# Audio tower on one core: the gating product and the end of the step size leave VectorE, and the looped bodies are written out

## The chip, the cores and the metric

One Trainium2 chip, one of its cores. The time of a run is the device time of the whole kernel in microseconds; the median of three runs counts.

## The reference

64 sequences of 256 samples with 128 features are cut into 31 overlapping patches each (16 samples, step 8), embedded to 192 numbers and normed; then comes a selective state-space block with a residual, then a routed feed-forward with three experts, of which each sequence takes one. Cut to the part in which the change lies:

```python
xn = layernorm(layernorm(h)) * ln_w + ln_b
zxbcdt = xn @ W_in                            # z, xBC, dt_raw
xBC = silu(conv4(xBC) + conv_b)               # causal convolution, 4 taps
dt = softplus(dt_raw + dt_bias)               # 6 heads
decay = exp(dt * -exp(A_log))
h_t = h_{t-1} * decay_t + (dt_t * x_t) outer B_t
y_t = h_t @ C_t + D * x_t
g = y * silu(z)                               # the gating product
g = g * rsqrt(mean(g * g) + eps) * rms_w
out = g @ W_out + x
```

## The kernel before

Stage one works in eight groups (`NG`) of eight sequences, each group two tiles of 124 rows (31 patches of four sequences, tile `j` 0 and 1). It is a software pipeline written out by hand for every engine: `body(g)` holds the embedding of group g, the norms, projections, convolution and step size of group g-1, the state mixing, gating and output projection of group g-2, and the last norm of group g-3. A body runs from g = 0 to 10; with `live` the parts that have no group fall away. Engines meet by semaphores only: each step counts one up, and whoever needs it waits for a number. So the order of work on an engine is that of the code, and a late step holds up everything behind it on its engine. `bodies` writes the first three or four bodies and the last ones out and runs those between in a hardware loop (bodies 4 to 6 on TensorE and VectorE, 3 to 6 on the others). Stage two (routing and the experts, 18 tiles of four sequences) follows, after everything of stage one has gone to DRAM as `hid`.

The steps of this change, in their order in body g:

- TensorE: `prepare` of g-2 (scores L1466, the matmul with `deceye` L1473, six transposes L1480), the embedding of the first tile (L1401, L1403), norms turned (L1419), `blend` (L1494), the step-size input (L1430), then the second tile's embedding in four pieces with the projections (L1455) between them, `average`, and `emit` (output projection L1521, sums of squares L1526). `emit` waits for the gating and for all three gates of group g-1 (`a_z`), since it writes the bank `bP[0]`, which the third chunk of z was in.
- VectorE: `gating_y` writes y + D x to `gated` (L1175). `convolve` does three steps for each of four chunks (L1245), and `softplus` puts one small step on 12 columns behind each of them: 2 + u, its reciprocal, a series in s = u / (2 + u), the maximum with 0, then `dt`; behind the convolution stand `dtA` = dt * rate and its clamp (L1230, L1233), in the gaps of the second tile's embedding (L1085, L1087, statistics L1089, L1092). `gating_z` (L1184) multiplies `gated` by `zs` = silu(z) between the statistics of the first tile. `average` (L1163) is the copy of the means at the end; `prepare` of the next body waits for it.
- ScalarE: |dt_raw + bias| and its exponential u (L968, L971), copies of the projections (L978, L980), silu of the chunks (L991), the gates silu(z) (`gate`, L997), the square for the norm (L1010), the decay `dec` (L1018).
- GpSimd: roots and factors of the norms (L808 to L845), half of `mix` (L869), the low parts of one expert piece (`split_experts`, L851 and L854, in bodies 2 to 6 and 8), `dteye` (L899), the root of the second tile (L808, L809), `deceye` (L907).

`zs` and `gated` exist once: the first gate of group g-1 waits until the product of group g-2 has read `zs`.

## Time and profile before

| | |
|---|---|
| three runs, us | 416.44, 415.56, 413.69; median 415.56 |
| span of the profiled execution, us | 415.6 (that of a median run) |
| busy, us and share of the span | PE 334.2 (80%), PEld 313.9 (76%), DVE 260.9 (63%), POOL 192.6 (46%), ACT 173.1 (42%) |
| bodies 2 to 7 | 61.08 to 239.22 us |
| bodies 8 to 10, without an embedding | 239.22 to some 292 us, at a granted clock of 0.5 for most of it |
| stage two's tiles | from some 304 us |

The profile's busy time of an engine counts an instruction from its start to its end, also where it only stands still; idle time in front of an instruction has the name of what ended it. A granted clock of 1.00 is 2.4 GHz, 0.50 is 1.2 GHz. Times in a timeline are from the span's start.

### The profile page before, as it was taken

The page shows a single profiled execution, that of the slowest core. Times are in us where ns is not written, and L with a number is a line of the kernel's source. Part 1 is how long each engine was busy: PE and PEld are TensorE (multiplying, and loading weights), DVE is VectorE, ACT ScalarE, POOL GpSimd, SP SyncE. Part 2 cuts the span into 40 slices and gives each one's busy share as a digit, 9 for nine tenths or more (in the row PEclk, how much of TensorE's full clock was granted, in tenths as well). Part 3 has the DMA queues.
Part 4 walks back from the last instruction along what each step waited for, and adds up shares of the span by engine and source line. Part 5 has one row for each costly group of instructions (what it writes and reads, how often), then busy time and mean ns, then how long its engine had stood idle before and what let it go on. Part 6 is the DMA issues. An engine that isn't in the chain of part 4 may idle for free.

```text
span 415.6 us, 8178 instructions
## 1 busy us (share of the span) xinstructions
PE 334.2 (80%) x2236; PEld 313.9 (76%) x2237; DVE 260.9 (63%) x776; ACT 173.1 (42%) x373; POOL 192.6 (46%) x353
## 2 busy tenths in 40 slices
PE   3829879969979969969979979963308999899991
PEld 3829769959969959959969959953208988888981
DVE  0634678877977977977976877162514655566542
ACT  1611575644653653654553736210004444344430
POOL 2005354554654653663663481131055466666543
PEclk9968998978979979979969955556557999999998
DMA  8633050050050050040020000000011111111100
GB/s 227 150 103 101 3 164 3 6 160 1 25 159 5 24 158 4 21 158 4 20 58 7 20 4 24 0 9 11 18 46 29 30 38 35 34 31 30 26 16 22
DMA packets 16617, 20.62 MB, mean 50 GB/s; under 512 B 7047, under 2 KB 12821, under 8 KB 16397
## 3 DMA queue, kind: packets, MB, share of 16 engines
q1 hardware_dynamic: 12556, 17.15, 13.9%
q0 software_dynamic: 4032, 3.12, 3.2%
q8 instruction: 14, 0.23, 0.2%
q14 instruction: 15, 0.11, 0.1%
HBM read 16.83 MB, written 3.25 MB: 48 GB/s over the span
## 4 chain that ended last, share of the span: by engine, by line
PE 39%; DVE 17%; issue 14%; POOL 12%; DMA 9%; SPq 5%; ACT 2%; POOLq 1%; DVEq 1%; ACTq 0%
PE bank L1403 8%; DMA hid<-hrow 5%; DVE acc L1245 5%; PE bank L613 4%; PE bank L1401 3%; PE bank L1455 3%; PE bank L643 3%; PE bank L1473 3%; PE bank L1494 2%; POOL rows L426 2%; SPq L716 2%; DMA rows<-hid,idg 2%; PE bank L1480 2%; PE bank L1430 2%; POOL rs L833 2%
## 5 line engine op out<-in xcount | busy, mean ns | idle before, releaser
L1403 PE MATMUL bank<-WT,xTh 128*124 128x384 f32 x256 | 87.4, 396 | 0.1
L1401 PE MATMUL bank<-WT,xTl 128*124 128x192 f32 x240 | 65.4, 273 | 0.0
L1245 DVE SCALAR_TENSOR_TENSOR acc<-taps,cw,acc 128x240 f32<-128x240 f32 (+2 forms) x96 | 52.4, 545 | 5.9 <-ACT acc L980 5.9
L1403 PEld LDWEIGHTS bank<-WT,xTh 128*124 128x124 f32 x256 | 53.6, 209 | 0.3 <-issue 0.3
L1401 PEld LDWEIGHTS bank<-WT,xTl 128*124 128x124 f32 x240 | 50.8, 212 | 0.0
L643 PE MATMUL bank<-W2s,hTh 128*124 x108 | 34.2, 365 | 6.9 <-DVE hTl L577 6.7
L1455 PE MATMUL bank<-xnh,WIh 96*128 96x248 f32 x112 | 33.3, 298 | 0.0
L1455 PE MATMUL bank<-xnl,WIh 96*128 96x248 f32 x112 | 33.0, 295 | 0.0
L1455 PE MATMUL bank<-xnh,WIl 96*128 96x248 f32 x112 | 33.0, 295 | 0.0
L426 POOL DMA_INDIRECT rows<-hid,idg x18 | 25.8, 1432 | 12.3 <-issue 12.3
L437 POOL DMA_INDIRECT out<-res,ids x18 | 24.6, 1366 | 13.6 <-issue 13.6
L472 ACT ACTIVATE hTh<-bank 128x372 fp32r<-128x372 f32 x36 | 15.3, 478 | 33.7 <-PE bank L656 33.7
L613 PE MATMUL bank<-W1h,bTh 96*124 x72 | 28.0, 389 | 0.4 <-issue 0.4
L643 PEld LDWEIGHTS bank<-W2s,hTh 128*124 128x124 f32 x108 | 19.9, 185 | 10.4 <-issue 10.2
L1385 PE MATMUL bank<-ident,xraw 128*128 128x128 f32 x128 | 19.0, 295 | 9.1 <-DVE xTl L1065 9.1
L457 ACT ACTIVATE hg<-bank 124x384 f32<-124x384 f32 x36 | 17.7, 490 | 20.0 <-PE bank L613 20.0
L567 DVE TENSOR_SCALAR bb<-rows 124x192 f32<-124x192 f32 x18 | 8.5, 472 | 27.3 <-DMA rows<-hid,idg 27.2
L613 PE MATMUL bank<-W1h,bTl 96*124 x72 | 25.0, 347 | 0.0
L613 PE MATMUL bank<-W1l,bTh 96*124 x72 | 24.9, 346 | 0.0
L636 PE MATMUL bank<-W2s,hTl 128*124 x108 | 24.6, 255 | 0.0
L1385 PEld LDWEIGHTS bank<-ident,xraw 128*128 128x128 f32 x128 | 15.8, 155 | 10.8 <-DMA xraw<-in_x 7.9
L1455 PEld LDWEIGHTS bank<-xnl,WIh 96*128 96x128 f32 x112 | 23.2, 207 | 0.0
(194 smaller groups left out, 888.2 us busy)
## 6 DMA issues: line engine op xcount, KB each, us to landing
xraw<-in_x SPq DMA_DIRECT2D x16, 512.0 KB, 5.3
w1raw<-in_L_ffn_W SPq DMA_DIRECT2D x6, 288.0 KB
w2raw<-in_L_ffn_W SPq DMA_DIRECT2D x6, 288.0 KB, 3.5
wtraw<-in_L_tok_W SPq DMA_DIRECT2D x2, 768.0 KB, 7.0
hid<-hrow SPq DMA_DIRECT2D x16, 94.0 KB
wiraw<-in_L_attn_W_in SPq DMA_DIRECT2D x1, 676.5 KB, 11.4
CT<-BC SPq DMA_DIRECT2D x8, 62.0 KB, 4.0
woraw<-in_L_attn_W_out SPq DMA_DIRECT2D x1, 288.0 KB
```

The lines of the kernel that those rows point to most:

```text
L426: gp.indirect_dma_start(out=rows[:, p, :], out_offset=None, in_=hid, in_offset=bass.IndirectOffsetOnAxis(ap=idg[:, p:p + 1], axis=0), boun ...
L437: gp.indirect_dma_start(out=out_rows, out_offset=bass.IndirectOffsetOnAxis(ap=ids[:, p:p + 1], axis=0), in_=res[:, p, :], in_offset=None, ...
L457: ac.activation(hg[:, par, f * FH:(f + 1) * FH], eU[f][0:T, 0:FH], ACT.Gelu)\
L472: ac.activation(hTh[:, p, f * HT:(f + 1) * HT], eH[f][:, 0:HT], ACT.Copy)\
L613: last = te.matmul(eU[f][0:T, 0:FH], a[0:k, par, c * T:(c + 1) * T], b[0:k, w], start=(n == 0), stop=(n == 5))
L636: te.matmul(eD[p][0:T, DM:2 * DM], hTl[:, p, c * T:(c + 1) * T], W2s[:, ds(e_down * FC + c, 1), 0:DM].rearrange("p a d -> p (a d)"), start ...
L643: last = te.matmul(eD[p][0:T, 0:2 * DM], hTh[:, p, c * T:(c + 1) * T], W2s[:, ds(e_down * FC + c, 1), :].rearrange("p a d -> p (a d)"), st ...
L1245: st.did(ve.scalar_tensor_tensor(a[:, :, back * SB:T], p[:, :, 0:T - back * SB], cw[:, i, TAPS - 1 - back:TAPS - back], a[:, :, back * SB: ...
L1385: last = te.transpose(bT[h][:, r * 128:(r + 1) * 128], xraw[:, j, (4 * h + r) * F:(4 * h + r + 1) * F], ident[:, :])
L1401: te.matmul(bE[0:T, DM:2 * DM], lo[:, t % ST, w], WT[:, t, 0:DM], start=False, stop=False, skip_group_check=True)
L1403: last = te.matmul(bE[0:T, 0:2 * DM], hi[:, t % ST, w], WT[:, t, :], start=(t == 0), stop=(t == PL - 1), skip_group_check=True)
L1455: last = te.matmul(bIn[i][:, 0:T2], w[:, c, col:col + 128], a[:, c, :], start=(n == 0), stop=(n == 5))
```

## The change

The gating product is done by GpSimd, in body g behind the skip factors of the first tile and ahead of `split_experts`; a new semaphore `p_gate` tells that it is done, and the first gate, the square and `emit` wait for it. dt * rate and the clamp are done by GpSimd too, ahead of `dteye`. Of the softplus steps 2 + u and the maximum with 0 are done by ScalarE, behind its exponential; the rest moves up by one place, so that `dt` is ready one convolution step before the last. `bodies` has no loop any more: all eleven bodies are written out. The constant `two` is a new tile, with one memset.

```diff
@@ -351,7 +353,9 @@
         LNP, LNP_RS0, LNP_H0, LNP_RS1, LNP_SKIP = 10, 2, 4, 7, 10
-        SP, SP_DT = 15, 13
+        SP, SP_DT = 11, 11
+        PDT, PDT_RATE, PDT_EYE = 4, 2, 3
+        ADT = 5
         OV, OV_MS, OV_STAT = 10, 1, 8
...
@@ -670,13 +674,9 @@
-        def bodies(eng, body, first, end, last):
-            for g in range(first):
-                body(g)
-            with eng.Fori(first, end) as g:
-                body(g)
-            for g in range(end, last + 1):
+        def bodies(body, last):
+            for g in range(last + 1):
                 body(g)
...
@@ -887,14 +887,26 @@
+                if live(g - 2):
+                    u = g - 2
+                    pool.wait_ge(v_gate, NC * u + NC)
+                    pool.wait_ge(a_z, NC * u + NC)
+                    gp.tensor_tensor(gated[:, :, :], gated[:, :, :], zs[:, :, :], ALU.mult).then_inc(p_gate, 1)
                 if not isinstance(g, int) or 2 <= g < NG - 1:
                     split_experts(g - 2)
                 elif g == NG:
                     split_experts(PIECES - 1)
                 if live(g - 1):
                     q = g - 1
-                    st = Steps(pool, p_dt, 2, q)
+                    st = Steps(pool, p_dt, PDT, q)
                     pool.wait_ge(v_sp, SP * q + SP_DT)
+                    need(pool, a_dt, ADT * q)
+                    if q == 0:
+                        pool.wait_ge(v_wo, NC + 1)
+                    st.then(gp.tensor_tensor(dtA[:, :, :], dt[:, :].rearrange("p (u h) -> p u h", u=2),
+                                             rate[:, :].unsqueeze(1).broadcast_to((T, 2, H)), ALU.mult))
+                    st.did(gp.tensor_scalar(dtA[:, :, :], dtA[:, :, :], DECAY_MAX / RATE_UNIT, None, ALU.min))
                     need(pool, v_mix, 4 * (q - 1) + 3)
@@ -902,12 +914,12 @@
                 if live(g - 1):
-                    pool.wait_ge(a_dt, 3 * q + 3)
+                    pool.wait_ge(a_dt, ADT * q + ADT)
                     need(pool, t_sd, 4 * (q - 1) + 2)
                     st.did(gp.tensor_tensor(deceye[:, :, :],
                                             eye[:, :].unsqueeze(1).broadcast_to((T, 2 * H, NP)),
                                             dec[:, :].unsqueeze(2).broadcast_to((T, 2 * H, NP)), ALU.mult))
-            bodies(pool, body, 3, NG - 1, NG + 2)
+            bodies(body, NG + 2)
             stage_two_pool(pool)
@@ -967,8 +979,12 @@
                       .then_inc(a_dt, 1)
-                    act.wait_ge(a_dt, 3 * q + 1)
+                    act.wait_ge(a_dt, ADT * q + 1)
                     ac.activation(dtw[:, 1, :], dtw[:, 0, :], ACT.Exp, scale=-1.0).then_inc(a_dt, 1)
+                    act.wait_ge(a_dt, ADT * q + 2)
+                    ac.activation(dtw[:, 2, :], dtw[:, 1, :], ACT.Identity, bias=two[:, :]).then_inc(a_dt, 1)
+                    ac.activation(dtw[:, 8, :], dtv[:, :, :].rearrange("p u h -> p (u h)"), ACT.Relu)\
+                      .then_inc(a_dt, 1)
@@ -987,13 +1003,13 @@
                             need(act, t_sd, 4 * q)
-                            need(act, v_gate, 4 * (q - 1) + 3)
+                            need(act, v_gate, NC * q)
                         ac.activation(BC[:, :] if i == 0 else xs[:, i - 1, :], acc[:, i, :], ACT.Silu)\
                           .then_inc(a_si, 1)
                     def gate(i):
                         act.wait_ge(t_in, NCH * q + CH + i + 1)
-                        need(act, v_gate, 4 * q)
+                        need(act, p_gate, q)
                         ac.activation(zs[:, i, :], bIn[CH + i][:, 0:T2], ACT.Silu).then_inc(a_z, 1)
@@ -1005,7 +1021,7 @@
                     u = g - 2
-                    act.wait_ge(v_gate, 4 * u + 4)
+                    act.wait_ge(p_gate, u + 1)
                     need(act, t_out, u)
@@ -1013,8 +1029,7 @@
                     silu(3)
-                    act.wait_ge(v_sp, SP * q + SP)
-                    need(act, p_dt, 2 * q)
+                    act.wait_ge(p_dt, PDT * q + PDT_RATE)
                     ac.activation(dec[:, :], dtA[:, :, :].rearrange("p u h -> p (u h)"), ACT.Exp,
...
@@ -1175,19 +1190,10 @@
-            def gating_z(u):
-                st = Steps(dve, v_gate, 4, u)
-                st.n = NC
-                st.settle()
-                dve.wait_ge(a_z, NC * u + NC)
-                st.did(ve.tensor_tensor(gated[:, :, :], gated[:, :, :], zs[:, :, :], ALU.mult))
             def step_sizes(q):
                 dve.wait_ge(t_dt, q + 1)
-                need(dve, a_dt, 3 * q)
-                need(dve, v_sp, SP * q)
+                need(dve, a_dt, ADT * q)
                 ve.tensor_tensor(dtv[:, :, :],
@@ -1202,13 +1208,12 @@
                 if n == 0:
-                    dve.wait_ge(a_dt, 3 * q + 2)
-                    st.did(ve.tensor_scalar(w, u, 2.0, None, ALU.add))
+                    dve.wait_ge(a_dt, ADT * q + 3)
+                    st.did(ve.reciprocal(rc, w))
                     return
                 st.settle()
-                if n == 1:
-                    st.did(ve.reciprocal(rc, w))
-                elif n == 2:
+                n += 1
+                if n == 2:
                     st.did(ve.tensor_tensor(s, u, rc, ALU.mult))
@@ -1218,19 +1223,11 @@
                     st.did(ve.scalar_tensor_tensor(lp, p, 1.0, s, ALU.add, ALU.mult))
-                elif n == 5 + terms:
-                    st.did(ve.tensor_scalar(rl, dtv[:, :, :].rearrange("p u h -> p (u h)"), 0.0, None,
-                                            ALU.max))
-                elif n == 6 + terms:
-                    need(dve, p_dt, 2 * (q - 1) + 1)
+                else:
+                    dve.wait_ge(a_dt, ADT * q + 4)
+                    need(dve, p_dt, PDT * (q - 1) + 3)
                     st.did(ve.scalar_tensor_tensor(dt[:, :], lp, 2.0, rl, ALU.mult, ALU.add))
                     assert st.n == SP_DT
-                elif n == 7 + terms:
-                    st.did(ve.tensor_tensor(dtA[:, :, :], dt[:, :].rearrange("p (u h) -> p u h", u=2),
-                                            rate[:, :].unsqueeze(1).broadcast_to((T, 2, H)), ALU.mult))
-                else:
-                    st.did(ve.tensor_scalar(dtA[:, :, :], dtA[:, :, :], DECAY_MAX / RATE_UNIT, None, ALU.min))
@@ -1245,7 +1242,8 @@
                         a[:, :, back * SB:T], ALU.mult, ALU.add))
-                    softplus(q, 3 * i + back - 1)
+                    if 3 * i + back - 1 < SP:
+                        softplus(q, 3 * i + back - 1)
@@ -1324,8 +1322,6 @@
                     statistics_b(g, 0, 0)
-                if live(g - 2):
-                    gating_z(g - 2)
                 if live(g):
@@ -1336,8 +1332,6 @@
                 for step in range(4):
-                    if live(g - 1) and 3 * CH + step < SP:
-                        softplus(g - 1, 3 * CH + step)
                     if live(g):
...
@@ -1468,8 +1462,8 @@
                     pe.wait_ge(v_mask, 4)
-                pe.wait_ge(p_dt, 2 * u + 2)
-                need(pe, v_gate, 4 * (u - 1) + 3)
+                pe.wait_ge(p_dt, PDT * u + PDT)
+                need(pe, v_gate, NC * u)
                 te.matmul(bY[1][0:T, 0:2 * H * NP], same[:, :],
@@ -1515,7 +1509,7 @@
                     pe.wait_ge(v_wo, NC + 1)
-                pe.wait_ge(v_gate, 4 * u + 4)
+                pe.wait_ge(p_gate, u + 1)
                 for j in range(2):
```

On GpSimd, the end of body 2, from the last of the first tile's skip factors to `deceye`, before:

```order
L844 TENSOR_TENSOR rs<-rs,mv 124x1
L845 TENSOR_TENSOR rs<-rs,minus_one 124x1
L851 TENSOR_TENSOR W1l<-w1raw,W1h 97x768
L854 TENSOR_TENSOR W2s<-w2raw,W2s 128x3x192
L899 TENSOR_TENSOR dteye<-eye,dt 124x372
L808 TENSOR_TENSOR rs<-mv,eps 124x1
L809 TENSOR_TENSOR rs<-rs,neg_half 124x1
L907 TENSOR_TENSOR deceye<-eye,dec 124x372
```

and now:

```order
L844 TENSOR_TENSOR rs<-rs,mv 124x1
L845 TENSOR_TENSOR rs<-rs,minus_one 124x1
L895 TENSOR_TENSOR gated<-gated,zs 128x744
L851 TENSOR_TENSOR W1l<-w1raw,W1h 97x768
L854 TENSOR_TENSOR W2s<-w2raw,W2s 128x3x192
L907 TENSOR_TENSOR dtA<-dt,rate 124x12
L909 TENSOR_SCALAR dtA<-dtA 124x12
L911 TENSOR_TENSOR dteye<-eye,dt 124x372
L808 TENSOR_TENSOR rs<-mv,eps 124x1
L809 TENSOR_TENSOR rs<-rs,neg_half 124x1
L919 TENSOR_TENSOR deceye<-eye,dec 124x372
```

The product (L895) has come ahead of the split, and the two steps of `dtA` ahead of `dteye`.

On VectorE, body 2 between the convolution of the first chunk and that of the second, before:

```order
L1245 SCALAR_TENSOR_TENSOR acc<-taps,cw,acc 128x2x112
L1212 TENSOR_TENSOR dtw<-dtw 124x12
L1109 BN_STATS st<-h 124x6
L1184 TENSOR_TENSOR gated<-gated,zs 128x744
L689 TENSOR_TENSOR idle<-idle 1x1
L1112 BN_AGGR mv<-st 124x2
```

and now, where L1219 is the softplus step behind the last one of the chunk, and L1124 and L1127 are the statistics:

```order
L1242 SCALAR_TENSOR_TENSOR acc<-taps,cw,acc 128x2x112
L1219 TENSOR_TENSOR dtw<-dtw 124x12
L1124 BN_STATS st<-h 124x6
L689 TENSOR_TENSOR idle<-idle 1x1
L1127 BN_AGGR mv<-st 124x2
```

The product is gone from between the statistics.

On VectorE, body 2 from the convolution's last but one step to the end of the second tile's statistics, before:

```order
L1245 SCALAR_TENSOR_TENSOR acc<-taps,cw,acc 128x2x116
L1220 SCALAR_TENSOR_TENSOR dtw<-dtw 124x12
L1245 SCALAR_TENSOR_TENSOR acc<-taps,cw,acc 128x2x112
L1222 TENSOR_SCALAR dtw<-dtv 124x12
L1226 SCALAR_TENSOR_TENSOR dt<-dtw 124x12
L1085 TENSOR_TENSOR emb<-bank,tokb 124x192
L1230 TENSOR_TENSOR dtA<-dt,rate 124x12
L1087 TENSOR_TENSOR emb<-bank,emb 124x192
L1233 TENSOR_SCALAR dtA<-dtA 124x12
L1089 BN_STATS st<-emb 124x6
L689 TENSOR_TENSOR idle<-idle 1x1
L1092 BN_AGGR mv<-st 124x2
```

and now, from the step that writes `dt`:

```order
L1242 SCALAR_TENSOR_TENSOR acc<-taps,cw,acc 128x2x116
L1229 SCALAR_TENSOR_TENSOR dt<-dtw 124x12
L1242 SCALAR_TENSOR_TENSOR acc<-taps,cw,acc 128x2x112
L1100 TENSOR_TENSOR emb<-bank,tokb 124x192
L1102 TENSOR_TENSOR emb<-bank,emb 124x192
L1104 BN_STATS st<-emb 124x6
L689 TENSOR_TENSOR idle<-idle 1x1
L1107 BN_AGGR mv<-st 124x2
```

`dt` has moved up ahead of the last convolution step, and nothing stands between the embedding's steps.

## Rows read from the trace of the kernel before

**Rows 1.** Bodies 2, 3, 5: length, busy PE, PEld, DVE, ACT, POOL, PEclk, DMA
```profile
61.08:89.93 28.85, 25.58 (x195) 24.31 (x195) 23.86 (x61) 16.15 (x34) 14.93 (x25) 0.92 0.19 57
89.93:120.35 30.42, 27.39 (x203) 25.92 (x203) 24.78 (x74) 16.16 (x34) 16.29 (x28) 0.89 0.19 56
151.04:181.75 30.71, 27.58 (x202) 26.12 (x203) 24.77 (x73) 16.15 (x34) 16.43 (x28) 0.89 0.20 66
```

**Rows 2.** Waits of PE in body 5: total, times, longest
```profile
PE bank L1466 <- DVE means L1163: 2.1, 1, 2.1
PE bank L1473 <- POOL deceye L907: 1.0, 1, 1.0
```

**Rows 3.** Timeline of DVE in body 5: start, length
```profile
160.16 0.36 DVE L1085 TENSOR_TENSOR emb<-bank,tokb 124x192 f32<-124x192 f32 x1 [2.21 <-PE bank L1403]
...
168.87 0.92 DVE L1184 TENSOR_TENSOR gated<-gated,zs 128x744 f32<-128x744 f32 x1
...
172.65 2.06 DVE L1245 SCALAR_TENSOR_TENSOR acc<-taps,cw,acc 128x232 f32<-128x232 f32 x1
174.63 1.36 DVE L1218 SCALAR_TENSOR_TENSOR dtw<-dtw 124x12 f32<-124x12 f32 x1
...
177.72 0.17 DVE L1222 TENSOR_SCALAR dtw<-dtv 124x12 f32<-124x12 f32 x1
...
178.01 0.35 DVE L1085 TENSOR_TENSOR emb<-bank,tokb 124x192 f32<-124x192 f32 x1
...
179.78 0.16 DVE L1092 BATCH_NORM_AGGREGATE mv<-st 124x2 f32<-124x6 f32 x1
```

**Rows 4.** The tile acc: the convolution's steps on DVE, min/median/max ns
```profile
L1245 DVE SCALAR_TENSOR_TENSOR acc<-taps,cw,acc x96: 423/455/2060, 49.9 to 258.6; 128x240 f32<-128x240 f32 x32, 128x232 f32<-128x232 f32 x32, 128x224 f32<-128x224 f32 x32
```

**Rows 5.** Timeline of POOL in body 5
```profile
155.44 2.04 POOL L869 TENSOR_TENSOR mix<-score,prod 124x744 f32<-124x744 f32 x1
...
172.62 1.83 POOL L851 TENSOR_TENSOR W1l<-w1raw,W1h 97x768 f32 x1
174.42 1.56 POOL L854 TENSOR_TENSOR W2s<-w2raw,W2s 128x576 f32 x1
178.17 0.81 POOL L899 TENSOR_TENSOR dteye<-eye,dt 124x372 f32<-124x372 f32 x1 [2.19 <-DVE dt L1226]
```

**Rows 6.** Timeline of all engines in body 2
```profile
64.84 1.57 POOL L869 TENSOR_TENSOR mix<-score,prod 124x744 f32<-124x744 f32 x1 [0.47 <-DVE prod L1137]
...
68.76 0.36 DVE L1085 TENSOR_TENSOR emb<-bank,tokb 124x192 f32<-124x192 f32 x1 [0.35 <-PE bank L1403]
...
70.02 0.16 DVE L1092 BATCH_NORM_AGGREGATE mv<-st 124x2 f32<-124x6 f32 x1
```

**Rows 7.** Timeline of ACT in bodies 5 and 7
```profile
171.12 0.36 ACT L997 ACTIVATE zs<-bank 128x248 f32<-128x248 f32 x1
...
172.39 0.63 ACT L997 ACTIVATE zs<-bank 128x248 f32<-128x248 f32 x2
...
179.56 0.21 ACT L1018 ACTIVATE dec<-dtA 124x12 f32<-124x12 f32 x1
...
233.24 0.63 ACT L997 ACTIVATE zs<-bank 128x248 f32<-128x248 f32 x2
```

**Rows 8.** Timeline of PE in bodies 5, 7 and 8
```profile
173.69 2.11 PE L1521 MATMUL bank<-WO,gated 128*124 128x192 f32 x12
...
234.63 2.11 PE L1521 MATMUL bank<-WO,gated 128*124 128x192 f32 x12
...
239.22 1.60 PE L1473 MATMUL bank<-deceye,same 124*124 124x372 f32 x2 [0.67 <-POOL deceye L907]
...
260.29 4.18 PE L1521 MATMUL bank<-WO,gated 128*124 128x192 f32 x12
```

**Rows 9.** Windows of half a us, columns as in rows 1
```profile
157.00:157.50 0.50, 0.50 (x5) 0.50 (x4) 0.50 (x2) 0.00 (x0) 0.50 (x2) 0.81 0.00 0
65.00:65.50 0.50, 0.50 (x5) 0.50 (x5) 0.50 (x2) 0.23 (x1) 0.50 (x1) 0.97 0.00 0
```

More of the change, by code:

```diff
@@ L125, in audio_tower @@
         minus_one = sb("minus_one", [128, 1])
+        two = sb("two", [T, 1])
         var_k = sb("var_k", [128, 2])
@@ L318, in audio_tower @@
         v_gate = sem("v_gate")
+        p_gate = sem("p_gate")
         a_sq = sem("a_sq")
@@ L481, in stage_two_dve @@
             averages_done(dve)
-            dve.wait_ge(p_mask, 15)
+            dve.wait_ge(p_mask, 16)
             st = Steps(dve, v_r, VR_ALL, 0)
@@ L585, in stage_two_pe @@
             averages_done(pe)
-            pe.wait_ge(p_mask, 15)
+            pe.wait_ge(p_mask, 16)
             for c in range(2):
@@ L766, in body @@
                     load_experts(g - 1)
-            bodies(sp, body, 3, NG - 1, NG + 2)
+            bodies(body, NG + 2)
             stage_one_done(sp)
@@ L781, in _ @@
             gp.memset(neg_half[:, :], -0.5).then_inc(p_mask, 1)
-            for dst, value in ((eps[:, :], EPS), (minus_one[:, :], -1.0), (var_k[:, 0:1], 1.0),
+            for dst, value in ((eps[:, :], EPS), (minus_one[:, :], -1.0), (two[:, :], 2.0), (var_k[:, 0:1], 1.0),
                                (var_k[:, 1:2], 1.0 + EPS), (var_c[:, 0:1], EPS), (var_c[:, 1:2], EPS * EPS)):
@@ L789, in _ @@
                              pattern=[[-1, 128]], channel_multiplier=1).then_inc(p_ident, 1)
-            pool.wait_ge(p_mask, 8)
+            pool.wait_ge(p_mask, 9)
             gp.affine_select(out=later[:, :], in_=ones[0:T, 0:NP], compare_op=ALU.is_gt, fill=0.0, base=0,
@@ L909, in body @@
                                             dec[:, :].unsqueeze(2).broadcast_to((T, 2 * H, NP)), ALU.mult))
-            bodies(pool, body, 3, NG - 1, NG + 2)
+            bodies(body, NG + 2)
             stage_two_pool(pool)
@@ L1033, in _ @@
             raw_weights_read(act)
-            bodies(act, body, 3, NG - 1, NG + 1)
+            bodies(body, NG + 1)
             stage_two_act(act)
@@ L1053, in _ @@
             dve.wait_ge(p_idle, 1)
-            dve.wait_ge(p_mask, 9)
+            dve.wait_ge(p_mask, 10)
             for r in range(PL // 2):
@@ L1134, in mixing_a @@
                                          later[:, :].unsqueeze(1).broadcast_to((T, 2 * H, NP)), ALU.mult))
-                dve.wait_ge(p_dt, 2 * u + 1)
+                dve.wait_ge(p_dt, PDT * u + PDT_EYE)
                 st.did(ve.tensor_tensor_scan(prod[:, :, :].rearrange("p a t -> p (a t)"),
@@ L1167, in gating_y @@
             def gating_y(u):
-                st = Steps(dve, v_gate, 4, u)
+                st = Steps(dve, v_gate, NC, u)
                 need(dve, t_out, u)
@@ L1176, in gating_y @@
                                                    ALU.mult, ALU.add))
-            def gating_z(u):
-                st = Steps(dve, v_gate, 4, u)
-                st.n = NC
-                st.settle()
-                dve.wait_ge(a_z, NC * u + NC)
-                st.did(ve.tensor_tensor(gated[:, :, :], gated[:, :, :], zs[:, :, :], ALU.mult))
             def step_sizes(q):
                 dve.wait_ge(t_dt, q + 1)
-                need(dve, a_dt, 3 * q)
-                need(dve, v_sp, SP * q)
+                need(dve, a_dt, ADT * q)
                 ve.tensor_tensor(dtv[:, :, :],
@@ L1359, in _ @@
             raw_weights_read(dve)
-            bodies(dve, body, 4, NG - 1, NG + 2)
+            bodies(body, NG + 2)
             stage_two_dve(dve)
@@ L1450, in project @@
                     else:
-                        need(pe, v_gate, NC + (NC + 1) * (q - 1))
+                        need(pe, v_gate, NC * q)
                     n = 0
@@ L1570, in _ @@
             turn_x(1, 1, 0)
-            bodies(pe, body, 4, NG - 1, NG + 2)
+            bodies(body, NG + 2)
             stage_two_pe(pe)
```

## The prediction

> **What bounds the kernel now.** I first cut the span at the starts of the first step matmul (L1473), which opens each turn of the software pipeline; "body g" is the stretch from that of body g to the next. Body 3 takes 30.42 us and body 5 30.71 us, of which TensorE is busy 27.4 and 27.6, VectorE only 24.8 [rows 1]. So no engine is full, and the next view is what TensorE waits for in body 5: 2.1 us for the copied means (L1163, the last VectorE step before the body ends) and 1.0 us for `deceye` [rows 2]. Both come behind one chain, which the timelines of VectorE, GpSimd and ScalarE show. VectorE works through the convolution with the softplus steps in its gaps, reaches the second embedding at 178.01 and has its statistics (L1092) at 179.94 [rows 3]; GpSimd then takes the root, builds `deceye`, and TensorE starts the next body at 181.75. The decay exponential, which `deceye` needs too, is done by 179.77 [rows 7], so it is not late.
>
> In that chain one thing stands out. A convolution step takes 455 ns at the median, but the slowest 2060 [rows 4]: it is the one at 172.65, which ends at 174.71, just behind GpSimd's `W1l` (172.62 to 174.45). The 12-column step behind it takes 1.36 us and ends at 175.99, with GpSimd's `W2s` at 175.98 [rows 3, 5]. VectorE gets in about one instruction between two long GpSimd ones; beside them it stands still.
>
> **The change part by part.** All of it in the frame of body 5.
>
> The product leaves VectorE. L1184 is 0.92 us [rows 3]; the aggregate behind it must wait for the statistics ahead of it anyway, so I count -0.7 us for VectorE, and the same for GpSimd, whose root and skip factors wait for that aggregate: `W1l` could start at 171.9 instead of 172.62.
>
> The product comes to GpSimd, ahead of `W1l` and `W2s`. No row shows it there. The nearest are the eight `mix` products with 744 columns as well: 1.57 us in body 2, 2.04 in body 5, where VectorE was in its way [rows 5, 6]. I take 1.57, since nothing of VectorE's is ahead of it here, and keep 2.04 for the range. The convolution steps that fall beside it read two operands from SBUF like the one held up for 2.06 us, so I let VectorE stand still for all of it. `W2s` then ends at 175.98 - 0.7 + 1.57 = 176.85, which is 0.87 later. The engine that was to be relieved has lost 0.9 us by then.
>
> The softplus gives some of it back. From the end of `W2s` to the embedding VectorE now needs 2.03 us (175.98 to 178.01); two small steps there go away, 0.29 us by the starts at 177.72 and 178.01. Embedding: 176.85 + 2.03 - 0.29 = 178.59. From there to the end of the statistics it took 1.93 us, with the rate product and the clamp in the gaps [rows 3]; without such steps it took 1.42 us in body 2 (68.76 to 70.18) [rows 6]. So 180.01 against 179.94: **+0.1 us**. One thing may be worse. `dt` is ready about 0.5 before the embedding step, then GpSimd does the rate product and the clamp (0.2 us each, my estimate from the softplus steps of 0.17) and `dteye`, 0.81 us [rows 5]; this ends near 179.8, while VectorE's BN_STATS would start at 179.4. If `dteye` holds that up too, the statistics end at 180.3, +0.35. I take **+0.2 us a body**, between the two; with the product at 2.04 it is +0.7, and with 2.04 and the hold-up +0.8.
>
> The Trainium skill has a rule for that open point: "SBUF — State Buffer", section "SBUF: two separate sides", says that GpSimd and VectorE exclude each other for a whole instruction where VectorE's has two SBUF inputs or runs in a two-port mode. The rows of the convolution agree; no row here shows BN_STATS, which has one input, beside a GpSimd instruction. By that rule the hold-up falls away, and a body would cost +0.1 instead of +0.2.
>
> The gates move. ScalarE overwrites `zs` only after the product has read it, and TensorE's output projection (L1521) waits for all three gates, since it writes a bank that the third reads. From the start of the first gate to the end of the third it is 1.90 us (171.12 to 173.02) [rows 7]. The product now ends near 173.5, so the gates end near 175.45, 2.4 later, and L1521 starts at 175.5 instead of 173.69 [rows 8]: TensorE stands 1.8 us earlier in the body instead of at its end. In body 5 the 3.1 us that it waits there [rows 2] cover this. In body 7 they don't: its gates ended at 233.87, L1521 began at 234.63, and the wait ahead of the next body is 0.67 us [rows 7, 8]. There 233.87 + 2.4 - 234.63 = 1.6, less 0.67, some +0.9. Body 7 has no `W1l` behind the product and VectorE loses less in it; I take **+0.5 us**, the middle between that and nothing.
>
> Two small ScalarE steps (the sum with 2 and the maximum with 0) are about 0.2 us each and stand where ScalarE waits for TensorE: nothing. Body 1 has the new softplus but no product, so it gains 0.29 + 0.51 = **-0.8 us**. Writing the loops out: body 3 (not looped on TensorE and VectorE) is 0.29 us shorter than body 5 [rows 1]. Were all of this the loop, three bodies would give -0.9; but I find no wait in body 5 that only the loop explains, so I take 0 and keep -0.9 for the range.
>
> Not all of this adds up over the bodies. The first part of a body runs at 1.2 GHz. The granted clock came back to 2.4 GHz at 65.0 in body 2 (0.97 over the half us behind it) and at 157.2 in body 5 (0.81 over the half us around it) [rows 9], 92.2 us apart over three bodies, while the bodies' starts are 90.0 apart [rows 1]. Body 2 started 3.9 us ahead of that rise and reached its first embedding step after 7.6 us (68.76); body 5 started 6.2 ahead and needed 9.1 (160.16) [rows 3, 6]. Per us of later start that is 0.65 us less of slow work. Bodies of 30.7 us look as if held by it: a body that gets 0.2 us longer starts later against the rise and gets back two thirds. The +0.2 of bodies 2 to 6 then ends as a shift of 0.2 / 0.65 = +0.3 us once, and the -0.8 of body 1 is lost in the same way. Added without this it would be -0.8 + 5 x 0.2 = +0.2.
>
> **Sum.** +0.3 and +0.5 for body 7; bodies 8 and 9 run TensorE at the low clock (L1521 4.18 us instead of 2.11) [rows 8] with the new work hidden beside it, and stage two isn't touched. The profiled span of 415.6 us is the median of the three runs: 415.6 + 0.8 = **416.4 us**.
>
> **The rivals.**
> (A) The product runs beside VectorE without holding it. For it: the `xTl` steps, which read PSUM, keep their time beside `mix`. Against it: both steps beside `W1l` and `W2s`. VectorE would be some 1.5 us earlier, and TensorE would bind: L1521 at 175.5, and from there to the next body 181.75 - 173.69 less the 3.1 us of waits, 4.96, gives 180.5, -1.25 a body. Six bodies and body 1 are -8.3, 407.3 us; held back by the clock's rise only some -2. I put it at 410 us. Chance 0.12.
> (B) Slower: the new gap ahead of L1521 takes the clock. In body 5 the projection ran at 2.4 GHz (2.11 us; 4.18 in body 8 at 1.2 GHz), with no gap ahead of it. With 1.8 us of gap the fall may come during it. Of the 4.96 us of work from L1521 on, 2.85 stand behind it; at half speed they take up to 2.85 more, say 2.5. 175.5 + 4.96 + 2.5 = 182.96 against 181.75: +1.2 a body, six of them +7, **423 us**; it decides where the slow work exceeds the 1.25 us of wait that are left (3.1 less 1.85). For it: the clock is lost once in every body already, behind the waits at its end. Against it: the projection itself keeps TensorE busy without a break. The Trainium skill, "TensorE: Matmul & The Clock Gate", section "HAM oscillation — how this bites in real kernels", describes loops that fall back to the low clock in every turn because of one wait; the trace agrees for the wait that is there, none shows a gap here. Chance 0.22.
> (C) The shift changes the clock in bodies 7 and 8, where everything runs at half speed now. L1521 alone would give back 2.1 us there [rows 8]; with what stands around it up to 6: 410 to 413 us, and I take 411. Chance 0.06.
>
> **How the numbers follow.** The forecast has 0.60. Its own range is 414.5 (all of the loop's -0.9, no hold-up) to 419.5 (+0.8 in each of five bodies and body 7). A measurement of this kernel tells about 1% from no change (4.2 us; the three runs span 2.7). Faster by more than that: most of A, C and a little of the forecast, 0.20. Slower: most of B and the forecast's upper end, 0.24. Within: 0.56. The range goes from 411 to 422.
>
> **What would show it.** GpSimd's product at 1.5 to 2.1 us, `W1l` behind it, and a convolution step of some 1.5 us beside it: right; a VectorE step of 0.5 us there: A. L1521 of a middle body some 1.8 us behind the last embedding matmul, the granted clock at full through it: right; at half: B. The first VectorE statistics of the second tile some 1.4 us behind its embedding step. Bodies 3 to 6 still 30.7 us long. The prediction is wrong if these bodies shorten to under 30 us, which would mean that VectorE was not held, or if body 8 gets its clock back.

## The result, and the profile after

The changed kernel takes 405.48 us (median of four runs, 405.13 to 406.24), the kernel before, beside it, 416.0 us: a ratio of 0.9745 with a 95% interval of 0.9695 to 0.9795. It is 2.5% faster, where 416.4 us [411 to 422] was forecast. In this document a run that lies more than 1.5% above the fastest of its kernel is called slow, and ratios are taken from the other runs alone.

The page of the changed kernel shows that VectorE was not relieved: 262.9 us against 260.9 before. TensorE is busy for 8.6 us less, and the output projection (L1515) now has idle time ahead of it:

```profile
span 404.1 us, 7601 instructions
...
PE 325.6 (81%) x2236; PEld 306.7 (76%) x2237; DVE 262.9 (65%) x736; ACT 176.9 (44%) x389; POOL 214.5 (53%) x378
...
L1515 PE MATMUL bank<-WO,gated 128*124 128x192 f32 x96 | 24.3, 421 | 10.4 <-ACT zs L1013 10.4
```

The profiled spans differ by 11.5 us. By the starts of the first step matmul: body 2 starts 0.5 earlier, and bodies 2 to 8 are longer by 0.2, then shorter by 0.3, 1.7, 2.4, 3.1, 0.5 and 2.1; 1.1 us comes behind them. The windows of bodies 2, 3, 5 and 6, columns as in [rows 1]:

```profile
60.61:89.66 29.05, 25.75 (x194) 24.37 (x194) 23.95 (x56) 16.56 (x37) 17.36 (x28) 0.94 0.20 63
89.66:119.76 30.10, 28.25 (x202) 26.79 (x202) 25.40 (x73) 17.02 (x37) 21.03 (x34) 0.88 0.21 63
148.71:176.99 28.28, 26.43 (x203) 25.22 (x203) 24.76 (x69) 16.78 (x37) 20.03 (x32) 0.94 0.23 69
176.99:204.57 27.58, 24.90 (x203) 23.58 (x202) 24.51 (x68) 16.49 (x37) 18.52 (x31) 1.00 0.17 52
```

In body 5 VectorE is busy as long as before (24.76 against 24.77) while the body is 2.43 us shorter and the granted clock is 0.94 instead of 0.89. VectorE's timeline of body 5 says where the 2.43 us are:

```profile
155.38 0.35 DVE L1100 TENSOR_TENSOR emb<-bank,tokb 124x192 f32<-124x192 f32 x1
...
166.60 2.02 DVE L1242 SCALAR_TENSOR_TENSOR acc<-taps,cw,acc 128x232 f32<-128x232 f32 x1
168.54 1.78 DVE L1223 SCALAR_TENSOR_TENSOR dtw<-dtw 124x12 f32<-124x12 f32 x1
170.25 1.66 DVE L1242 SCALAR_TENSOR_TENSOR acc<-taps,cw,acc 128x224 f32<-128x224 f32 x1
...
173.26 0.35 DVE L1100 TENSOR_TENSOR emb<-bank,tokb 124x192 f32<-124x192 f32 x1
...
174.04 0.36 DVE L1104 BATCH_NORM_STATS2 st<-emb 124x6 f32<-124x192 f32 x1
...
174.58 0.16 DVE L1107 BATCH_NORM_AGGREGATE mv<-st 124x2 f32<-124x6 f32 x1
```

From the body's start to the first embedding step it is 155.38 - 148.71 = 6.67 us, before 160.16 - 151.04 = 9.12 [rows 3]: -2.45. From there to the end of the statistics 19.36 against 19.78: -0.42. From there to the next body 2.25 against 1.81: +0.44. The whole gain of this body lies in the first part, in which the change moved nothing. Half-us windows show why; the clock is the first of the last three columns:

```profile
150.50:151.00 0.50, 0.50 (x6) 0.50 (x5) 0.50 (x5) 0.50 (x2) 0.14 (x1) 1.00 0.20 82
157.00:157.50 0.50, 0.50 (x7) 0.50 (x6) 0.50 (x4) 0.26 (x1) 0.38 (x1) 1.00 0.00 0
...
170.00:170.50 0.50, 0.07 (x1) 0.07 (x1) 0.50 (x2) 0.38 (x2) 0.50 (x2) 0.92 0.05 14
170.50:171.00 0.50, 0.50 (x2) 0.50 (x3) 0.50 (x1) 0.00 (x0) 0.50 (x1) 0.50 0.00 0
173.00:173.50 0.50, 0.50 (x4) 0.50 (x3) 0.50 (x2) 0.12 (x1) 0.40 (x1) 0.50 0.58 178
173.50:174.00 0.50, 0.50 (x4) 0.50 (x3) 0.47 (x2) 0.48 (x2) 0.42 (x2) 0.66 0.89 326
174.00:174.50 0.50, 0.50 (x7) 0.50 (x6) 0.43 (x3) 0.50 (x1) 0.50 (x1) 1.00 1.04 278
```

Before, the clock was at 1.2 GHz over the first 6 us of this body and came back at 157.2 [rows 9]. Now body 5 starts at 2.4 GHz; the low stretch comes at 170.4, where the projection begins, and is over at 173.8. TensorE's timeline around the body's end and its waits in body 5, and ahead of them the projection of body 3:

```profile
111.38 3.25 PE L1515 MATMUL bank<-WO,gated 128*124 128x192 f32 x12 [1.84 <-ACT zs L1013]
...
170.43 3.88 PE L1515 MATMUL bank<-WO,gated 128*124 128x192 f32 x12 [1.85 <-ACT zs L1013]
...
176.99 0.89 PE L1467 MATMUL bank<-deceye,same 124*124 124x372 f32 x2
```

```profile
PE bank L1515 <- ACT zs L1013: 1.8, 1, 1.8
PE bank L1467 <- POOL deceye L919: 0.9, 1, 0.9
```

The 3.1 us at the body's end [rows 2] have become 1.8 ahead of the projection and 0.9 at the start of body 5. The projection runs at half speed (3.88 instead of 2.11), beside VectorE's convolution, and body 6 starts at 176.99, only 0.5 us after `deceye` is done (176.45). Body 3 fares worse: there the clock falls at 112.4, during the projection, and stays low until 122.6, over the rest of the body and the first 3 us of body 4; body 3 is only 0.3 us shorter than before. GpSimd's part in body 5, as forecast but for its earlier place:

```profile
166.57 1.79 POOL L895 TENSOR_TENSOR gated<-gated,zs 128x744 f32<-128x744 f32 x1
168.32 1.97 POOL L851 TENSOR_TENSOR W1l<-w1raw,W1h 97x768 fp32r<-97x768 f32 x1
170.25 1.41 POOL L854 TENSOR_TENSOR W2s<-w2raw,W2s 128x576 fp32r<-128x576 f32 x1
...
173.83 0.81 POOL L911 TENSOR_TENSOR dteye<-eye,dt 124x372 f32<-124x372 f32 x1
...
175.64 0.81 POOL L919 TENSOR_TENSOR deceye<-eye,dec 124x372 f32<-124x372 f32 x1
```

The theory from here on ("clock theory"): the product's place behind the gates moves TensorE's idle time, and with it the stretch of low clock, from the critical first part of a body to work that is hidden. Its rivals: the loops, the softplus steps, and relief of VectorE.

### The profile page after: what moved, and what is told of

Same layout as the page of the kernel before. It is cut to its first block, busy times and chain, and to the rows that moved or that the text cites. A ratio compares the mean times of both kernels' runs of the same rounds, so it can differ in the third digit from the quotient of the medians.

```text
span 404.1 us, 7601 instructions
## 1 busy us (share of the span) xinstructions
PE 325.6 (81%) x2236; PEld 306.7 (76%) x2237; DVE 262.9 (65%) x736; ACT 176.9 (44%) x389; POOL 214.5 (53%) x378
## 3 DMA queue, kind: packets, MB, share of 16 engines
HBM read 16.83 MB, written 3.25 MB: 50 GB/s over the span
## 4 chain that ended last, share of the span: by engine, by line
PE 40%; DVE 17%; POOL 14%; issue 10%; DMA 9%; SPq 5%; ACT 3%; POOLq 1%; DVEq 1%; ACTq 0%
PE bank L1397 7%; DVE acc L1242 6%; DMA hid<-hrow 6%; PE bank L617 5%; PE bank L1449 4%; PE bank L1395 3%; PE bank L647 3%; PE bank L1515 3%; SPq L716 3%; PE bank L1488 2%; POOL rows L430 2%; PE bank L1379 2%; DMA rows<-hid,idg 2%; POOL rs L833 2%; PE bank L1424 2%
## 5 line engine op out<-in xcount | busy, mean ns | idle before, releaser
L1397 PE MATMUL bank<-WT,xTh 128*124 128x384 f32 x256 | 80.8, 373 | 0.1
L1242 DVE SCALAR_TENSOR_TENSOR acc<-taps,cw,acc 128x240 f32<-128x240 f32 (+2 forms) x96 | 62.1, 647 | 4.1 <-ACT acc L996 3.8
L1395 PE MATMUL bank<-WT,xTl 128*124 128x192 f32 x240 | 62.4, 260 | 0.0
L1397 PEld LDWEIGHTS bank<-WT,xTh 128*124 128x124 f32 x256 | 49.6, 194 | 0.3 <-issue 0.3
L1395 PEld LDWEIGHTS bank<-WT,xTl 128*124 128x124 f32 x240 | 46.9, 196 | 0.0
L1515 PE MATMUL bank<-WO,gated 128*124 128x192 f32 x96 | 24.3, 421 | 10.4 <-ACT zs L1013 10.4
L1515 PEld LDWEIGHTS bank<-WO,gated 128*124 128x124 f32 x96 | 21.4, 247 | 12.0 <-ACT zs L1013 12.0
L1379 PE MATMUL bank<-ident,xraw 128*128 128x128 f32 x128 | 20.7, 314 | 7.3 <-DVE xTl L1080 7.3
```

Source lines behind the costliest of these rows:

```text
L1242: st.did(ve.scalar_tensor_tensor(a[:, :, back * SB:T], p[:, :, 0:T - back * SB], cw[:, i, TAPS - 1 - back:TAPS - back], a[:, :, back * SB: ...
L1379: last = te.transpose(bT[h][:, r * 128:(r + 1) * 128], xraw[:, j, (4 * h + r) * F:(4 * h + r + 1) * F], ident[:, :])
L1395: te.matmul(bE[0:T, DM:2 * DM], lo[:, t % ST, w], WT[:, t, 0:DM], start=False, stop=False, skip_group_check=True)
L1397: last = te.matmul(bE[0:T, 0:2 * DM], hi[:, t % ST, w], WT[:, t, :], start=(t == 0), stop=(t == PL - 1), skip_group_check=True)
L1515: te.matmul(bP[0][0:T, j * DM:(j + 1) * DM], gated[:, c, j * T:(j + 1) * T], WO[:, c, :], start=(c == 0), stop=(c == NC - 1))
```

## The experiments

The "written-out kernel" is the kernel before without its loops, the first of these experiments. Of each edit the main lines are shown; the renumbered semaphores that go with them are left out.

**Bodies written out, nothing else**

```diff
-            for g in range(first):
-                body(g)
-            with eng.Fori(first, end) as g:
-                body(g)
-            for g in range(end, last + 1):
+            for g in range(last + 1):
                 body(g)
```

> The kernel before with its bodies written out, nothing else. Clock theory (the gain of the changed kernel is TensorE's granted clock: its idle now stands ahead of the output projection, so the low stretch no longer falls on the first part of a body): no gap is moved here, so 413 to 417 us, bodies 3 to 6 still 30 to 30.8 us, and the deceye matmul at half clock (1.60 us). Loop theory (the loops were what cost): 404 to 408 us. A part of it, some -0.9 us for the three looped bodies, is allowed by both.

413.49 us, ratio 0.9913 [0.9881, 0.9946]. The loops are worth 0.9%, not 2.5%. TensorE still waits for the means (2.1 us) at the end of body 5. Body 4 is 1.7 us shorter than before, 5 and 6 0.9 and 0.4, so bodies 4 (29.01 us) and 5 lie below the expected 30 to 30.8; body 4's low clock ends 3 us after the body's start, not 6. Bodies 5 and 6:

```profile
150.45:180.27 29.82, 27.09 (x202) 25.54 (x202) 24.75 (x74) 16.17 (x34) 16.47 (x28) 0.90 0.21 64
180.27:210.48 30.21, 27.28 (x202) 25.84 (x203) 24.76 (x74) 16.16 (x34) 16.45 (x28) 0.90 0.13 40
```

**A wait added, nothing moved** (bodies written out, on ScalarE)

```diff
                 if live(g - 1):
+                    act.wait_ge(v_cv, 3 * CH * q + 8)
                     gate(1)
```

> Bodies written out, and ScalarE's second gate waits until VectorE has done the eighth convolution step; no work is moved or taken away, a wait is added. TensorE should then stand some 1 to 2 us ahead of the output projection instead of at the body's end. Clock theory: the added wait makes the kernel faster than the same kernel without it, 405 to 411 us, bodies 3 to 6 at 28 to 29.5 us, the deceye matmul mostly at full clock (0.8 to 0.9 us). Theories of less VectorE work, of the softplus, or of the loops: no gain from a wait, 414 to 420 us.

403.7 us, ratio 0.9677 [0.962, 0.9735], beside the same runs of the kernel before as the written-out kernel: 9.8 us less by a wait. TensorE's waits in body 5 (total, times, longest), and the body's window:

```profile
PE bank L1470 <- POOL deceye L903: 1.7, 2, 0.9
PE bank L1518 <- ACT zs L993: 1.6, 1, 1.6
PE bank L1463 <- DVE means L1160: 0.4, 1, 0.4
```

```profile
150.09:177.83 27.74, 24.89 (x203) 23.57 (x203) 24.74 (x74) 16.22 (x34) 17.24 (x28) 1.00 0.23 70
```

VectorE is as busy as without the wait (24.74 against 24.75 us), the idle time is split much as in the changed kernel, and the clock is at full from 124.1 to 229.9. No theory of less work can explain this run. It came out below its expected range, but not in every body: bodies 2 to 4 are as long as without the wait (28.86, 30.46 and 29.01 us), and bodies 3 and 4 still begin at the low clock. The gain lies in bodies 5 to 8, with 2.1 to 2.5 us each.

**Only the product on GpSimd** (bodies written out; softplus, rate product and clamp as before)

```diff
+                    gp.tensor_tensor(gated[:, :, :], gated[:, :, :], zs[:, :, :], ALU.mult).then_inc(p_gate, 1)
                 if not isinstance(g, int) or 2 <= g < NG - 1:
                     split_experts(g - 2)
...
-                if live(g - 2):
-                    gating_z(g - 2)
```

> Bodies written out and only the gating product on GpSimd; softplus, rate product and clamp stay on VectorE as before. Clock theory: the product behind the gates makes the gap ahead of the output projection, so 405 to 409 us with that gap at 1.6 to 2.2 us. Softplus theory (the relief of VectorE by the small steps is the gain): 414 to 418 us.

416.83 us median, but one run took 407.93 and the three others 416.46 to 418.12, so no ratio is given. The one run lies in the expected range, the three don't. The trace is of one of the three, 417.2 us, and there is none of the run of 407.93, so what follows is shown for that execution only. The gap is there (1.75 to 2.18 us), as the clock theory says, and the gain isn't. Body 6:

```profile
206.60 2.90 PE L1514 MATMUL bank<-WO,gated 128*124 128x192 f32 x12 [2.03 <-ACT zs L1000]
```

```profile
182.12:214.64 32.52, 30.49 (x203) 28.63 (x203) 25.76 (x74) 16.50 (x34) 19.34 (x31) 0.81 0.12 37
208.50:209.00 0.50, 0.50 (x4) 0.50 (x3) 0.50 (x3) 0.00 (x0) 0.00 (x0) 0.50 0.86 135
```

Here the clock falls during the projection, at 208, and stays low until 218.2, through the rest of this body and into the next, as in body 3 of the changed kernel. This is rival B's mechanism, and in this body more than its price: 1.9 us above the 30.63 before, where B had 1.2. So in neither place did a gap ahead of the projection gain by itself; what counts, by these traces, is on which work the low stretch lies.

**The change without the product** (product back on VectorE; the other parts kept)

```diff
-                    gp.tensor_tensor(gated[:, :, :], gated[:, :, :], zs[:, :, :], ALU.mult).then_inc(p_gate, 1)
...
+                if live(g - 2):
+                    gating_z(g - 2)
```

> The changed kernel with the product back on VectorE; the moved softplus steps, the rate product and the clamp on GpSimd, and the written-out bodies stay. Clock theory: no gap ahead of the output projection, so the gain is mostly gone, 411 to 416 us. Softplus theory: 404 to 409 us, the gain stays.

406.9 us, ratio 0.9775 [0.9726, 0.9824]; the clock theory as I had it expected 411 to 416, and missed, and the softplus theory's 404 to 409 came. The small steps alone give 6.6 us on top of the written-out bodies, and the ratio can't be told from that of the changed kernel: its time alone doesn't say that the product's place made the gain. Windows of bodies 4 and 5, and of two half us in body 5:

```profile
116.42:145.95 29.53, 27.31 (x202) 25.87 (x203) 24.07 (x70) 16.56 (x37) 17.11 (x30) 0.90 0.20 64
145.95:174.31 28.36, 26.29 (x202) 24.85 (x202) 23.84 (x70) 16.55 (x37) 17.14 (x30) 0.92 0.22 67
```

```profile
148.00:148.50 0.50, 0.50 (x5) 0.50 (x3) 0.50 (x3) 0.30 (x1) 0.33 (x2) 0.50 0.02 8
150.00:150.50 0.50, 0.50 (x7) 0.50 (x5) 0.50 (x2) 0.50 (x2) 0.50 (x2) 1.00 0.00 0
```

Bodies 3 to 7 all start at the low clock, but in every other one (3, 5, 7) it is back some 3.5 us after the start (body 5: by 149.5), in the others after 5.8. What is work and what is clock here, the next runs separate.

**TensorE kept at work at the body's end** (bodies written out)

```diff
                     turn_x(2 * g + 3, 1, g + 1)
+                if live(g - 2) and live(g) and live(g + 1):
+                    warm(22)
+
+            def warm(n):
+                for i in range(n):
+                    te.matmul(bY[1][:, 384:512], WT[:, i % PL, 0:128], WT[:, i % PL, 128:256],
+                              start=True, stop=True, skip_group_check=True)
```

> The kernel before with its bodies written out, and at the end of bodies 2 to 6 TensorE does 22 matmuls of 128 columns more, whose result nobody reads, where it stood idle for 3.1 us; nothing else changes. By the transposes of the same width (0.13 us each) they take 2.6 to 2.9 us. Clock theory: TensorE keeps its clock over the body's end, the deceye matmul runs at 2.4 GHz and bodies 3 to 6 come down from 29.0 to 30.5 to about 27.7 us, as in the kernel with the added wait: 403 to 408 us, against 413.5 for the same kernel without these matmuls. If what helped there was anything else that the wait does (the order on ScalarE, say): 413 to 417 us.

403.64 us, ratio 0.9691 [0.9668, 0.9714]. No other engine was touched and TensorE was given work, and bodies 3 to 6 are 27.74 us each, the same as bodies 5 and 6 with the added wait. Body 5:

```profile
145.18:172.92 27.74, 26.99 (x225) 26.07 (x225) 24.74 (x74) 16.08 (x34) 17.24 (x28) 1.00 0.22 70
```

This and the added wait show that the low clock made these bodies long: two opposite edits, one idle stretch at the body's end, and in both cases a body at the full clock of 27.74 us.

**The changed kernel with its new gap filled**

```diff
                 if live(g - 2):
+                    if live(g + 1):
+                        need(pe, v_xl, 4 * g + 5)
+                        for i in range(16):
+                            te.matmul(bT[0][:, 0:128], WT[:, i, 0:128], WT[:, i, 128:256],
+                                      start=True, stop=True, skip_group_check=True)
                     pe.wait_ge(a_z, NC * (min(g, NG) if isinstance(g, int) else g))
                     emit(g - 2)
```

> The changed kernel, with 16 matmuls of 128 columns more on TensorE ahead of the output projection, in a bank that is free there, with a result that nobody reads: they fill the 1.6 to 1.85 us for which it waits for the gates. Clock theory: the idle time goes back to the body's end (some 1.5 us ahead of the deceye matmul), and what counts is whether the clock is lost there: if it is, bodies of 28.5 to 30 us and 407 to 412 us; if not, bodies of 27 to 27.7 us and 400 to 404 us. A plain theory of work (less idle, same chain): 405 us, no change, since VectorE and GpSimd set the body's end.

402.74 us, ratio 0.9702 [0.964, 0.9763], within the 400 to 404 expected for a clock that is kept; the interval overlaps that of the changed kernel, so the run is read by its bodies. The clock is at full from 63.3 to 172.5, and bodies 3 to 5 are 27.8 us each; body 6 loses the clock just behind its start and takes 29.25. Body 5, all the work of the change at 2.4 GHz:

```profile
144.44:172.24 27.80, 26.65 (x218) 25.43 (x218) 24.68 (x69) 16.58 (x37) 19.69 (x31) 1.00 0.23 71
```

**Softplus part and added wait** (the kernel without the product, and the wait ahead of `gate(1)`)

```diff
+                    act.wait_ge(v_cv, 3 * CH * q + 8)
                     gate(1)
```

> The changed kernel with the product back on VectorE, and the added wait of ScalarE's second gate for the eighth convolution step: the softplus part and the shifted idle time together. Clock theory: the two add up, since one shortens the chain and the other takes the slow stretch off it: bodies 3 to 6 at 27 to 27.3 us, 398 to 402 us, below each alone (406.9 and 403.7). If the softplus part's gain and the wait's are the same thing (both only move the end of the body against the clock's rise): 403 to 407 us.

399.07 us, ratio 0.9591 [0.957, 0.9612], within its 398 to 402. Most of the two adds up: alone they take 1.4% and 2.4% off the written-out kernel's ratio, together 3.2%. Bodies 4 to 6 are 26.9 us each; body 3 begins at the low clock. Body 5, with the product on VectorE:

```profile
143.09:169.98 26.89, 24.86 (x202) 23.57 (x202) 23.81 (x70) 16.56 (x37) 17.92 (x30) 1.00 0.22 71
```

**The product earlier on GpSimd** (the changed kernel; the product between the root and the scale of the first tile)

```diff
                     root_a(g, 0)
+                    gp.tensor_tensor(gated[:, :, :], gated[:, :, :], zs[:, :, :], ALU.mult).then_inc(p_gate, 1)
                     scale(g, 0)
...
-                    gp.tensor_tensor(gated[:, :, :], gated[:, :, :], zs[:, :, :], ALU.mult).then_inc(p_gate, 1)
                     split_experts(g - 2)
```

> The changed kernel with the product earlier on GpSimd, behind the root of the first tile and ahead of its scale: no convolution step stands beside it, and the gates come early, so that TensorE doesn't wait ahead of the output projection. Theory of VectorE's relief: the convolution is done 1 to 1.5 us earlier, bodies 3 to 6 at 26.8 to 27.5 us, 397 to 402 us. Clock theory: the idle time stands at the body's end again, 1 us or more; if the clock is lost there, 403 to 411 us, with the deceye matmul at half clock.

407.52 us, ratio 0.978 [0.9733, 0.9827], in the clock theory's range. The gates come early, and the wait is at the body's end again; body 5:

```profile
PE bank L1461 <- DVE means L1179: 1.8, 1, 1.8
...
145.87:176.17 30.30, 27.59 (x203) 26.14 (x203) 24.78 (x69) 16.67 (x37) 19.29 (x31) 0.89 0.21 65
```

The clock is 0.89 again, as in [rows 1]. VectorE's relief (26.8 to 27.5 us a body) doesn't show. That this kernel is still as fast as the one without the product, with the low clock at the start of each of these bodies, wasn't taken apart.

**Only the product on GpSimd, its gap filled** (16 matmuls, in the same place as above)

```diff
+                        for i in range(16):
+                            te.matmul(bT[0][:, 0:128], WT[:, i, 0:128], WT[:, i, 128:256],
+                                      start=True, stop=True, skip_group_check=True)
```

> Bodies written out, only the product on GpSimd (the kernel that gave 408 to 418 us), with 16 matmuls of 128 columns more on TensorE ahead of the output projection, whose result nobody reads; they take 1.9 us and fill the gap of 1.75 to 2.2 us. Clock theory: that kernel was slow because the clock fell in the gap and the output projection ran at 1.2 GHz; filled, bodies 2 to 6 come to 28.4 to 29 us (27.74 of the filled kernel before, and 0.9 for the product beside VectorE), the projection stays at 2.2 us, and the time at 406 to 411 us. Theory of work alone (the product on GpSimd is that much slower for VectorE): 415 to 418 us, no change.

Seven runs lie between 408.03 and 414.73, with a median of 411.9; the five that enter the ratio have a median of 410.44, ratio 0.9841 [0.9799, 0.9883]. The run of 407.93 without the filling is no slower than these, so it isn't shown that the filling gained. All projections of bodies 2 to 6 take 2.21 us, so the fall in the gap is gone, but bodies 3, 5 and 6 have some 3 us at the low clock near their start, and take 30.1 us instead of the expected 28.4 to 29. Body 4 begins without:

```profile
121.22:149.89 28.67, 26.64 (x219) 25.44 (x219) 25.62 (x73) 16.17 (x34) 19.02 (x29) 1.00 0.21 69
```

**Softplus part, and TensorE kept at work at the body's end** (18 matmuls, no added wait)

```diff
+                if live(g - 2) and live(g) and live(g + 1):
+                    warm(18)
```

> The changed kernel with the product back on VectorE (406.9 us), with 18 matmuls more at the end of bodies 2 to 6 where TensorE stood idle, some 2.1 us of work, and no added wait. Clock theory: the same as with the shifted gap, bodies 3 to 6 at 26.8 to 27 us, and body 2 at the full clock too where the shifted gap had still lost it, so 396 to 400 us. If the shifted gap had a gain of its own beside the clock: 402 to 406 us.

397.17 us, ratio 0.9518 [0.9483, 0.9553], the fastest; bodies 4 to 6 are 26.89 us each. One part of the expectation missed: body 3 still begins at the low clock.

## Why the prediction was wrong, point by point

At the full clock a body takes 27.74 us with neither part, 26.89 with the softplus part, 28.67 with the product, 27.80 with both. That is a table of work without the clock's losses, and the terms are read against it; the value with the product alone rests on one body, the others on three to six.

- **Product on GpSimd**: forecast 1.57 (to 2.04), VectorE at a standstill beside it, +0.87 a body. Measured 1.79; the convolution step beside it took 2.02; 27.80 - 26.89 = +0.91 a body (28.67 - 27.74 = +0.93 without the softplus). Right. VectorE loses what it was to gain, and rival A falls. So the sign that was to show the prediction wrong came (bodies 4 to 6 took 28.95, 28.28 and 27.58 us, under 30), and its reason didn't: VectorE was held.
- **Softplus**: forecast 0.29 + 0.51 = 0.80 back; measured 27.74 - 26.89 = 0.85. The hold-up by `dteye` that I allowed for didn't happen: L1104 took 0.36 us inside the 0.81 of L911. By the rule of the Trainium skill that I had weighed ("SBUF — State Buffer", section "SBUF: two separate sides") it should not have; the trace agrees.
- **Both in a body**: forecast +0.2, measured 27.80 - 27.74 = +0.06.
- **The gap ahead of the projection**: forecast +1.8 us in body 5, and there it is 1.85.
- **The step that failed** is "In body 5 the 3.1 us that it waits there [rows 2] cover this". It booked a shift of idle time at nothing, because the sum of waits stays the same. But the idle time at the body's end was what cost the first 6 us of each body their clock, and those lie on the chain. The added wait (-9.8 us) and the extra matmuls (ratio 0.9691, against 0.9913 for the written-out kernel) each took that away from several bodies without taking away any work.
- **Rival B** had the place and the mechanism (gap, fall of the clock, slow projection), and for the whole kernel the wrong sign: it charged the new low stretch and didn't credit the one that went away. In body 5 of the changed kernel the slow projection lies beside VectorE's convolution and costs at most the 0.5 us by which TensorE is behind `deceye`. In its body 3 the low stretch lasted into the next body, and the body took 30.10 us, 2.3 more than at the full clock; in the traced execution of the product alone the same made a body of 32.52 us. The Trainium skill's section on loops that lose the clock in each turn by one wait ("TensorE: Matmul & The Clock Gate", "HAM oscillation — how this bites in real kernels") describes the pattern of the kernel before, with a wait for a DMA. The trace agrees for waits on other engines, 2.1 and 1.0 us in body 5 [rows 2], and the extra matmuls bear it out.
- **"Held by the clock's rise"**: I let a body's shift against the rise give back two thirds. With the softplus part alone nothing was given back: 0.85 us less work a body is 4 to 5 us over five or six bodies, and 413.5 became 406.9. That it was more is not clear of the scatter (405.46 to 408.77). The clock came back some 3.5 us after the start of bodies 3, 5 and 7 and after 5.8 in 4 and 6; in the written-out kernel it took 4.7 to 6.2 us in all but body 4.
- **Loops**: taken at 0 with -0.9 as the bound; measured -3.6 us (0.9913). This term was mis-sized too.
- **Bodies 7 and 8**: forecast +0.5 and 0; they became 0.5 and 2.1 shorter. The clock is back at 255.8 instead of 283.5. That is rival C's place, given 0.06, and the prediction's other sign of being wrong; no run isolates why.

So most of the gain over the written-out kernel comes from the clock, not from less work. Of the 8.7 us by which the trace of the changed kernel is shorter, 4.2 lie in bodies 5 and 6, whose work at the full clock is the same but for 0.06 us, and 2.1 in body 8, with the clock's earlier return. Ahead of body 2 it is 1.5 us shorter: body 1 has the softplus steps and no product; the forecast had 0.8 there and let it be lost to the clock's rise. Bodies 2 to 4 together gain nothing. The 3.6 us of the loops come beside this. Part of these 3.6 is clock too (body 4's shorter low stretch); how much wasn't separated. Two things stay open. The first is when an idle stretch loses the clock: the gap ahead of L1515 lost it in bodies 3 and 5 (1.84 and 1.85 us; L1515 3.25 and 3.88) and kept it in 2, 4 and 6 (2.20, 1.62 and 1.62; L1515 2.21 each), and with the added wait the same split of idle time lost it at the end of body 3 and kept it at the end of body 5. The second is whether the product alone is faster than the written-out kernel, given its scatter.

## What to carry to other kernels

Where TensorE loses its clock in every turn of a pipeline, an idle stretch has a price by its place: ask which work the slow stretch will fall on, and credit the stretch that goes away as well as charging the new one. The price can't be read off the length of the idle stretch alone: in these traces stretches of the same length kept the clock in one body and lost it in the next. Compare the work of two versions in bodies at the full clock, and test a suspected clock loss by filling the idle stretch with matmuls that nobody reads. Here the best kernel keeps the product on VectorE, and takes its gain from the small steps and from TensorE kept at work (397.17 us, 4.8% below before).

## What the hardware showed that I had not expected

- A wait added on ScalarE made the kernel 2.4% faster (413.49 to 403.7 us).
- The same kernel gets its clock back early in one body and late in the next: in the kernel with the softplus part alone body 5 had it back 3.5 us after its start and took 28.36 us, body 4 after 5.7 and took 29.53; with the wait added, bodies 4 to 6 keep it, at 26.9.
- With matmuls that fill it up to the last 0.6 us, the end of body 2 still lost the clock (at 89.5 in the kernel with the softplus part and 18 matmuls), where 0.87 us in the same place lost none in the written-out kernel with 22. In the changed kernel with its gap filled, 0.89 us ahead of bodies 4 and 5 kept the clock and 0.89 us ahead of body 6 lost it (172.5).
